# A gated graph network in fp32r pairs: five families of tiles get new start addresses in SBUF

**Profiler page.** One profiled execution on the slowest core, in us unless ns is written; L12 is line 12 of the kernel. 1 busy time (PEld: TensorE's weight loads), 2 busy tenths in 40 slices (PEclk: granted clock), 3 DMA queues, 4 the chain that ended last, 5 costly groups with the idle time before them and its releaser, 6 DMA issues.

```text
span 936.6 us, 11934 instructions
## 1 busy us (share of the span) xinstructions
PE 923.3 (99%) x4085; PEld 764.5 (82%) x4085; DVE 703.5 (75%) x1227; ACT 492.6 (53%) x813; POOL 29.5 (3%) x42
## 2 busy tenths in 40 slices
PE   6999999999999999999999999999999999999997
PEld 5888888888888888888888888888888888888886
DVE  6777877688776787777877778776887579876765
ACT  4654455554555456545555456545554455555543
POOL 3000000000000000000000010000000000000000
PEclk9999999999999999999999999999999999999999
DMA  6221342213422133222332322323233222331112
GB/s 224 91 91 45 110 152 99 90 45 121 147 90 90 67 130 116 90 103 76 112 112 89 119 83 96 128 90 112 89 112 122 79 91 90 128 123 64 46 45 90
DMA packets 54162, 93.53 MB, mean 100 GB/s; under 512 B 5882, under 2 KB 39172, under 8 KB 54020
## 3 DMA queue, kind: packets, MB, share of 16 engines
q1 hardware_dynamic: 54128, 93.35, 27.7%
q10 hardware_dynamic: 20, 0.01, 0.0%
HBM read 44.05 MB, written 40.89 MB: 91 GB/s over the span
## 4 chain that ended last, share of the span: by engine, by line
PE 97%; DVE 1%; issue 1%; POOL 0%; ACT 0%; DMA 0%; POOLq 0%; DVEq 0%
PE bank L346 97%; DVE adjT_lo L602 0%; DVE hn_lo L606 0%; DVE h_last L678 0%; DVE cand L676 0%; DVE stats L611 0%; POOL w_rows L326 0%; DVE hf_lo L606 0%; POOL rstd L322 0%; PE bank L392 0%; DVE x_out L684 0%; DVE h_first L623 0%; DMA x_in<-in_x 0%; ACT cand L591 0%; ACT hn_hi L497 0%
## 5 line engine op out<-in xcount | busy, mean ns | idle before, releaser
L735 DVE TENSOR_TENSOR rh<-r_buf,hf 128x512 f32<-128x512 f32 x96 | 65.7, 689 | 135.0 <-ACT r_buf L554 135.0
L346 PE MATMUL bank<-adjT_hi,hn_hi 128*128 128x512 f32 x384 | 149.5, 389 | 0.8 <-DVE adjT_lo L602 0.8
L346 PE MATMUL bank<-adjT_hi,hn_lo 128*128 128x512 f32 x384 | 149.4, 389 | 0.0
L346 PE MATMUL bank<-adjT_lo,hn_hi 128*128 128x512 f32 x384 | 149.4, 389 | 0.0
L579 ACT ACTIVATE cand<-bank,gate_bias 128x512 f32<-128x512 f32 x94 | 64.8, 690 | 100.6 <-PE bank L346 100.6
L494 ACT ACTIVATE a_hi<-bank 128x512 fp32r<-128x512 f32 x96 | 56.9, 593 | 109.3 <-PE bank L346 109.2
L554 ACT ACTIVATE r_buf<-bank,gate_bias 128x512 f32<-128x512 f32 x96 | 66.2, 690 | 68.8 <-PE bank L346 68.8
L602 DVE TENSOR_TENSOR a_lo<-bank,a_hi 128x512 fp32r<-128x512 f32 x96 | 65.4, 682 | 43.6 <-ACT a_hi L494 43.6
L494 ACT ACTIVATE u_kept<-bank 128x512 f32<-128x512 f32 x96 | 57.5, 599 | 73.4 <-PE bank L346 73.4
L346 PEld LDWEIGHTS bank<-adjT_hi,hn_hi 128*128 128x128 f32 x384 | 72.1, 188 | 15.9 <-issue 1.0
L346 PEld LDWEIGHTS bank<-adjT_hi,hn_lo 128*128 128x128 f32 x384 | 72.1, 188 | 15.0
(11 more groups left out here) (88 smaller groups left out, 1847.4 us busy)
## 6 DMA issues: line engine op xcount, KB each, us to landing
h_bounce<-h_blocks SPq DMA_DIRECT2D x47, 512.0 KB, 2.6
h_nodes<-h_bounce SPq DMA_DIRECT2D x188, 128.0 KB, 2.8
x_in<-in_x SPq DMA_DIRECT2D x16, 512.0 KB, 4.6
x_out<-x_in SPq DMA_DIRECT2D x16, 512.0 KB, 2.9
f_bounce<-f_blocks SPq DMA_DIRECT2D x15, 512.0 KB, 2.6
f_feats<-f_bounce SPq DMA_DIRECT2D x60, 128.0 KB, 2.8
out<-x_out SPq DMA_DIRECT2D x14, 512.0 KB, 2.7
w_rows<-in_L_gnn_w_w SPq DMA_DIRECT2D x3, 512.0 KB, 8.3
```

The source lines that it names most:

```text
L346: last = pe.matmul(dst[:, :], w, m, start=start and i == 0, stop=stop and i == len(passes) - 1, skip_group_check=onto)
L735: dve.tensor_tensor(rh[:, c, :], r_buf[:, c, :], hf[s][:, c, :], ALU.mult).then_inc(rh_ready, 1)
```

**Old kernel.**

- time, median of 3 runs: 937.93 us (937.83 to 937.98)
- the profiled execution's own time: 938.42 us
- its span: 936.6 us
- TensorE busy: 923.3 us, 99%, 4,085 products and transposes
- weight loads busy (beside the products): 764.5 us, 82%
- VectorE busy: 703.5 us, 75%
- ScalarE busy: 492.6 us, 53%
- GpSimd busy: 29.5 us, 3%
- granted TensorE clock: 0.9 or more of full speed in all 40 slices

**Task.**

```python
h = relu(layernorm(x))
for _ in range(3):
    a = adj @ h                        # per graph; av = [a, a]
    z = sigmoid(av @ w3.T + h @ u3.T + biases)
    r = sigmoid(av @ w4.T + h @ u3.T + biases)
    hv = tanh(av @ w5.T + (r * h) @ u5.T + biases)
    h = (1 - z) * h + z * hv
out = x + h
```

**Change tried.** Tiles are allocated in another order, with three small unused tiles of 64, 64 and 128 bytes per partition between them. `hf_hi`, `hf_lo`, `w3T_hi` and `w3T_lo` then begin 64 bytes past a 2 KB boundary, `w4T_hi` and `w4T_lo` 128 bytes, `hn_hi`, `hn_lo`, `rh_hi` and `rh_lo` 256 bytes. The other large tiles stay on a boundary. The small tiles behind them (biases, statistics) move by 256 bytes. No instruction is changed.

```diff
-        wT_hi = {n: sb(f"{n}T_hi", [P, C, D], F32R) for n in w_rows}
-        wT_lo = {n: sb(f"{n}T_lo", [P, C, D], F32R) for n in w_rows}
+        wT_hi = {n: sb(f"{n}T_hi", [P, C, D], F32R) for n in ("w5", "u3", "u5")}
+        wT_lo = {n: sb(f"{n}T_lo", [P, C, D], F32R) for n in ("w5", "u3", "u5")}
...
-        hn_hi = [sb(f"hn_hi{s}", [P, M, D], F32R) for s in range(SETS)]
-        hn_lo = [sb(f"hn_lo{s}", [P, M, D], F32R) for s in range(SETS)]
         hf = [sb(f"hf{s}", [P, C, N]) for s in range(SETS)]
-        hf_hi = [sb(f"hf_hi{s}", [P, C, N], F32R) for s in range(SETS)]
-        hf_lo = [sb(f"hf_lo{s}", [P, C, N], F32R) for s in range(SETS)]
...
         rh = sb("rh", [P, C, N])
-        rh_hi, rh_lo = sb("rh_hi", [P, C, N], F32R), sb("rh_lo", [P, C, N], F32R)
         keep = sb("keep", [P, C, N])
         cand = sb("cand", [P, C, N])
+
+        by_64 = sb("by_64", [P, 16])
+        hf_hi = [sb(f"hf_hi{s}", [P, C, N], F32R) for s in range(SETS)]
+        hf_lo = [sb(f"hf_lo{s}", [P, C, N], F32R) for s in range(SETS)]
+        wT_hi["w3"], wT_lo["w3"] = sb("w3T_hi", [P, C, D], F32R), sb("w3T_lo", [P, C, D], F32R)
+        by_128 = sb("by_128", [P, 16])
+        wT_hi["w4"], wT_lo["w4"] = sb("w4T_hi", [P, C, D], F32R), sb("w4T_lo", [P, C, D], F32R)
+        by_256 = sb("by_256", [P, 32])
+        hn_hi = [sb(f"hn_hi{s}", [P, M, D], F32R) for s in range(SETS)]
+        hn_lo = [sb(f"hn_lo{s}", [P, M, D], F32R) for s in range(SETS)]
+        rh_hi, rh_lo = sb("rh_hi", [P, C, N], F32R), sb("rh_lo", [P, C, N], F32R)
+
```

**Outcome.** New time over old: 1.0122, so slower.

The changed kernel takes 949.40 us (949.39 to 949.43) beside 937.95 us before (937.83 to 938.01): 11.45 us more, a ratio of 1.0122, 95% interval 1.0109 to 1.0135. The forecast was no change.

A forecast was written before the change was run, and what follows sets the result against it. The prediction took TensorE to bound the kernel, through the distance between its products. Moved weights and moved streams each added 0, so 937.9 + 0 = 937.9 us, range 931 to 946; within 0.2% 0.59.

The forecast's parts named there:

- What bounds the kernel: TensorE, busy from 44 to 920 us: the end moves only with product distance (0.22 to 0.23 us), head or tail.
- A moved weight tile costs 0: Weights of w3, w4 and hn: 0 added, since weights at 0, 512, 1024 and 1536 bytes show the same pace.
- A moved streamed operand costs 0: Streams hf (64 bytes) and rh (256 bytes): 0 added, with less certainty, as no row shows one off a boundary.
- The way to slower that it named: hf and rh products each pay 7 ns for another 2 KB block: 8 us, 946 us; slower 0.24.
- The way to faster that it named: Equal weight and stream offsets cost now; up to 5/6 of products lose 5 ns each: 921 us; faster 0.17.
- VectorE's and ScalarE's instructions on the moved tiles: Could change by some tens of ns, but off the path, as TensorE never waits for them in the body.

**Why the prediction was wrong.**

**The cause.** The forecast was no change, 937.9 us. Each unit of work has six families of products of a weight block with a streamed row of 2 KB. TensorE keeps its 226.7 ns from one product to the next while the streamed operand and the weights begin at the same place modulo 256 bytes, and those of the family ahead began there as well. In the changed kernel three families do not match: hf is 64 bytes off the u3 weights, w4 128 bytes and w3 64 bytes off a. Their products cost 2.38, 3.73 and 3.82 us more over the run, and the first seven with w5 behind them, whose operands both begin on a boundary, 1.52 us. That is 11.5 us of the measured 11.45. With all tiles moved by the same 64 bytes the kernel took 937.97 us beside 937.91, so it is the difference of the starts and not the starts.

**What bounds the kernel: right.** The forecast said that the end moves only with the distance between products. Between 44 and 920 us TensorE was busy throughout before and after, its products' idle times are 0.0 to 0.8 us over the run, and their distances account for all of the difference.

**"A moved weight tile costs 0": wrong, and this is the step that failed.** The prediction added nothing to the sum for a moved weight tile. It rested on weights already being read at 0, 512, 1024 and 1536 bytes past a boundary at one pace. Those offsets are all multiples of 256, and so say nothing of 64 or 128. With w4 moved by 64 bytes and u5 by 128, and nothing else, the kernel took 948.51 us beside 937.91. In the changed kernel w4 and w3, both off the streamed a, took 7.6 of the 11.5 us. The third moved weight operand, hn, went by 256 bytes and cost 0.0 us, as the argument would have it.

**"A moved streamed operand costs 0": wrong for 64 bytes, right for 256.** The prediction gave this 0 as well, with less certainty and no row for it. hf at 64 bytes cost 2.38 us; rh at 256 cost 0.0. With hf at 64 and rh at 128 alone, the kernel took 946.42 us beside 937.91.

**The way to slower that it named: its size was near, its reason false.** It charged each product with hf or rh 7 ns for touching one more 2 KB block, 8 us together. A moved family did pay up to 6.6 ns per product (w3), but rh, moved by 256 bytes, touches one more block and paid nothing, and with all tiles 64 bytes on every row touches one more and nothing was paid. The time went past the upper bound of 946 us because the price was put on two families of streams, when it fell on three mismatched pairs and on a neighbour behind them.

**The way to faster that it named: the wrong way round.** It held that equal starts might cost something now, so that moving tiles apart would save up to 17 us. Equal starts are the fast case: with all of them at 64 bytes the kernel took the same 937.97 us as with all at 0 (937.91), and with three families mismatched 949.40. (The saving was priced for 5/6 of the products; by their counts it is 72 of 84, which rounds to the same 921 us.)

**The after-effect stood in no term of the forecast.** In the changed kernel it is the 1.52 us of w5. With every family matched, but residues changing from family to family, the kernel took 945.84 us beside 937.86: 41 to 43 ns at each of four changes per unit, spread over ten products, and 0 in the families that follow at the same residue. So giving the u3 weights the 64 bytes of hf in the changed kernel saved 1.7 us (947.73 us) and not the 2.4 us that the products with u3 had lost; and only 0.4 us of it came from them, 0.9 us from those with w4 behind them.

**Elsewhere.** VectorE's and ScalarE's instructions on the moved tiles did not change: writing rh_hi takes 628 ns and hf_lo 670 ns in both kernels.

**The weight loads beside the products.** Their own duration doesn't show the cost: a load of w4 takes 188 ns in the mean before, in the changed kernel, and with w4 and u5 moved alone. The Trainium skill, "TensorE: Matmul & The Clock Gate", section "Step-by-step: what each phase is for", gives TensorE two independent SBUF read ports and says that loading the next tile's weights doesn't steal read bandwidth from the running matmul. By that, one would expect the place of one against the other to cost nothing; the measurement decides against so wide a reading, since w4 and u5 moved alone cost 10.6 us. The Trainium skill, "SBUF — State Buffer", section "Operand start alignment", states rules for legality and says that its runs timed nothing, so it leaves the question open.

**What stays open.** Why it costs. The runs show that the relative start counts and that its effect outlasts the mismatch. A guess that no run tested is that two reads have to find a new phase to each other. They could be the stream and the load of the next weights, which the trace shows beside it: with w4 and u5 moved alone, the first product with u5 starts 6 ns late, behind a stream and weights that match. But that run's first product with w4, at 64 bytes, did not start late, and nothing took the two reads apart. Offsets that are no multiple of 64 were not tried, nor matched families that differ by another step than 64 bytes upward.

**What to carry to other kernels.**

Where TensorE is the bound and weights are loaded for every product, as here, give all its operands, streamed and stationary, the same start modulo 256 bytes in SBUF; which start that is didn't matter where it was tried (all at 0, all at 64 bytes, and two families at 128). A small tile allocated ahead of large ones shifts all of them alike and does no harm, while one in between splits them into groups, at some 40 ns per change of group (measured for steps of 64 bytes) or 4 to 7 ns per mismatched product. When a trace is to show that an offset is free, check that the offsets it has are not all multiples of the one period that matters.

**What the runs showed of the hardware.**

- Back-to-back fp32r products of 128 x 128 weights with 512 streamed elements, each with a weight load of its own, start every 226.7 ns at full granted clock; with the two operands' starts different modulo 256 bytes every 230.3 to 233.3 ns on average over a family (stream 64 bytes on with all weights on the boundary: 230.3; w3 weights 64 bytes on in the changed kernel: 233.3).
- The period is 256 bytes: 320, 384 and 512 acted as 64, 128 and 0, to 0.01 us in the four slowed families.
- A change of the common start by 64 bytes costs 41 to 43 ns, in the same ten distances (228 229 233 236 224 231 236 228 232 231, to 1 ns) at all four changes of a unit.
- The mean duration of the most slowed groups (w4 hi·hi) rises from 389 to 395 ns while their idle time stays 0.0: here the cost appears in no list of waits, and in full only in the distance between starts.
